# Attention value products: fp16 pairs with the queries stationary, or fp32 with the values stationary in four column tiles

### What does this kernel compute?

```python
x = x + tanh(g_xattn) * attention(layernorm(x), ctx, ctx)   # softmax(q k^T / 4, window 64) v, then Wo
x = x + tanh(g_ffn)   * experts(layernorm(x))               # top 2 of 8 by the gate, weighted sum
```

### What was edited?

Values (with 16 constant columns beside them, so that a head is 32 wide) and probabilities are held in fp32, each in one tile. Each matmul has one head's values stationary (128 x 32) and 64 queries moving, and four heads go to four groups of 32 output partitions. The output then has heads on partitions and queries along the free axis. ScalarE copies it to SBUF (`oT`), TensorE transposes it back per 128 queries, and VectorE divides once per 128 queries. The second exponential, the two low parts of the probabilities, and the low part of the values are gone.

```diff
-        vv = sb("vv", [P, 2, 2, TP, H, V1], F16)
-        pf = sb("pf", [P, 2, 2 * 512])
-        pr = sb("pr", [P, 3, 2, 2 * 512], F16)
+        vv = sb("vv", [P, 2, TP, H, VW])
+        pf = sb("pf", [P, 3, 2 * 512])
+        oT = sb("oT", [P, 2, 512])
...
-                for hh in range(HH):
-                    for n, (a, b) in enumerate(PASSES):
-                        mm = pe.matmul(ps[:, 6 + half, hh * 2 * V1:(hh + 1) * 2 * V1],
-                                       pr[:, u % 3, a, hh * P:(hh + 1) * P], vv[:, b, :, c, HH * half + hh, :],
-                                       start=n == 0, stop=n == 2)
+                for quad in range(HH // 4):
+                    for par in range(2):
+                        col = (2 * half + quad) * P + par * BLK
+                        for j in range(4):
+                            hh = 4 * quad + j
+                            mm = pe.matmul(ps[VW * j:VW * (j + 1), 6 + c % 2, col:col + BLK], vv[:, par, c, HH * half + hh, :],
+                                           pf[:, u % 3, hh * P + par * BLK:hh * P + (par + 1) * BLK],
+                                           start=True, stop=True)
...
+            def turn_values(i, c):
+
+                pe.wait_ge(s_oc, TP * i + c + 1)
+                for n in range(4):
+                    mm = pe.transpose(ps[:, 6 + c % 2, n * P:(n + 1) * P], oT[:, c % 2, n * P:(n + 1) * P], ident[:, :])
+                mm.then_inc(s_ot, 1)
...
+                    if u == 7:
+                        turn_values(i, 2)
                     values(i, u)
+                    if u in (3, 5):
+                        turn_values(i, u // 2 - 1)
                 if more:
                     for k in range(KC):
                         ctx_transposes(i + 1, k)
-                pe.wait_ge(s_a, 2 * TP * (i + 1))
+                turn_values(i, TP - 1)
+                pe.wait_ge(s_a, TP * (i + 1))
...
-                act.activation(pr[:, u % 3, 0, :], src, ACT.Exp, scale=1.0 / SC).then_inc(s_ph, 1)
-                if u >= 2:
-                    act.wait_ge(s_pl[u % 2], TP * i + u // 2)
-                act.activation(pf[:, u % 2, :], src, ACT.Exp, scale=1.0 / SC).then_inc(s_pf, 1)
+                act.activation(pf[:, u % 3, :], src, ACT.Exp, scale=1.0 / SC).then_inc(s_pf, 1)
+
+            def copy_values(i, c):
+                act.wait_ge(s_av, 2 * TP * i + 2 * c + 2)
+                after(act, s_ot, TP * i + c - 1)
+                act.activation(oT[:, c % 2, :], ps[:, 6 + c % 2, :], ACT.Copy).then_inc(s_oc, 1)
...
-                dve.reciprocal(rden[:, half, :], o[:, :, 1, DK]).then_inc(s_rd, 1)
-                dve.wait_ge(s_rd, 2 * TP * i + u + 1)
-                for r in range(2):
-                    rows = slice(r * BLK, (r + 1) * BLK)
-                    a = dve.tensor_tensor(
-                        att[rows, c, half * P:(half + 1) * P].rearrange("p (h d) -> p h d", h=HH),
-                        o[rows, :, r, 0:DK],
-                        rden[rows, half, :].unsqueeze(2).to_broadcast([BLK, HH, DK]), ALU.mult)
-                a.then_inc(s_a, 1)
+                dve.reciprocal(rden[:, c % 2, :], o[:, :, DK]).then_inc(s_rd, 1)
+                dve.wait_ge(s_rd, TP * i + c + 1)
+                dve.tensor_tensor(att[:, c, :].rearrange("p (h d) -> p h d", h=H), o[:, :, 0:DK],
+                                  rden[:, c % 2, :].unsqueeze(2).to_broadcast([P, H, DK]), ALU.mult).then_inc(s_a, 1)
...
-            def probs_low(i, u):
-
-                if u >= 3:
-                    pool.wait_ge(s_av, 2 * TP * i + u - 2)
-                pool.wait_ge(s_pf, 2 * TP * i + u + 1)
-                pool.tensor_tensor(pr[:, u % 3, 1, :], pf[:, 0, :], pr[:, u % 3, 0, :], ALU.subtract).then_inc(s_pl[0], 1)
```

More of the change, by code:

```diff
@@ L46, in flamingo_layer @@
     NB = S // BLK
-    V1 = DK + 1
+    VW = 2 * DK
     NEB = E * D // 512
@@ L116, in flamingo_layer @@
         epst = sb("epst", [P, TP])
-        rden = sb("rden", [P, 2, HH])
+        rden = sb("rden", [P, 2, H])
         lg = sb("lg", [P, TP, E])
@@ L152, in flamingo_layer @@
         s_qh, s_ql, s_kh, s_kl = sem("q_hi"), sem("q_lo"), sem("k_hi"), sem("k_lo")
-        s_vh, s_vl = sem("v_hi"), sem("v_lo")
+        s_vc = sem("v_copied")
         n_st, n_v2 = sem("stacked"), sem("v_shifted")
@@ L157, in flamingo_layer @@
         s_mt, s_mh, s_ml = sem("max_transposed"), sem("max_hi"), sem("max_lo")
-        s_st, s_ph, s_pf = sem("scores_t"), sem("probs_hi"), sem("probs")
-        s_pl = [sem("probs_lo_pool"), sem("probs_lo_vector")]
+        s_st, s_pf = sem("scores_t"), sem("probs")
         s_av, s_a = sem("av_product"), sem("att_done")
+        s_oc, s_ot = sem("av_copied"), sem("av_turned")
         s_at, s_ah, s_al = sem("att_transposed"), sem("attT_hi"), sem("attT_lo")
@@ L300, in shift_v @@
             def shift_v(i):
-                sp.wait_ge(s_vl, 2 * (i + 1))
-                sp.dma_start(vv[BLK:P, :, 0, :, :, :], vv[0:BLK, :, 1, :, :, :]).then_inc(n_v2, 16)
-                sp.dma_start(vv[0:BLK, :, 0, 1:TP, :, :], vv[BLK:P, :, 1, 0:TP - 1, :, :]).then_inc(n_v2, 16)
+                sp.wait_ge(s_vc, 2 * (i + 1))
+                sp.dma_start(vv[BLK:P, 0, :, :, :], vv[0:BLK, 1, :, :, :]).then_inc(n_v2, 16)
+                sp.dma_start(vv[0:BLK, 0, 1:TP, :, :], vv[BLK:P, 1, 0:TP - 1, :, :]).then_inc(n_v2, 16)
             def max_rows(i, half):
@@ L489, in first_pass @@
                 if g in (2, 3):
-                    pe.wait_ge(s_vl, 2 * i + g - 1)
+                    pe.wait_ge(s_vc, 2 * i + g - 1)
                 if g >= 4:
@@ L527, in values @@
                 c, half = divmod(u, 2)
-                pe.wait_ge(s_pl[u % 2], TP * i + u // 2 + 1)
+                pe.wait_ge(s_pf, 2 * TP * i + u + 1)
                 if u == 0:
                     pe.wait_ge(n_v2, 32 * (i + 1))
-                if u == 1:
+                if u == 2:
                     pe.wait_ge(s_ml, 2 * (i + 1))
-                if u >= 2:
-                    pe.wait_ge(s_a, 2 * TP * i + u - 1)
-                for hh in range(HH):
-                    for n, (a, b) in enumerate(PASSES):
-                        mm = pe.matmul(ps[:, 6 + half, hh * 2 * V1:(hh + 1) * 2 * V1],
-                                       pr[:, u % 3, a, hh * P:(hh + 1) * P], vv[:, b, :, c, HH * half + hh, :],
-                                       start=n == 0, stop=n == 2)
-                mm.then_inc(s_av, 1)
+                if u >= 4 and half == 0:
+                    pe.wait_ge(s_a, TP * i + c - 1)
+                for quad in range(HH // 4):
[6 more added lines that the diff above has]
+                                           start=True, stop=True)
+                mm.then_inc(s_av, 1)
+            def turn_values(i, c):
[3 more added lines that the diff above has]
+                mm.then_inc(s_ot, 1)
             def output_projection(i):
@@ L734, in v_high @@
                     after(act, s_av, 2 * TP * i)
-                high(vv[:, 0, 1, 2 * q:2 * q + 2, :, 0:DK], ps[:, 6 + q, :].rearrange("p (t h d) -> p t h d", t=2, h=H),
-                     s_v, 2 * i + q + 1, s_vh)
+                high(vv[:, 1, 2 * q:2 * q + 2, :, 0:DK], ps[:, 6 + q, :].rearrange("p (t h d) -> p t h d", t=2, h=H),
+                     s_v, 2 * i + q + 1, s_vc)
             def copy_gates(j):
@@ L777, in batch @@
                     exponentials(i, u)
+                    if u % 2:
+                        copy_values(i, u // 2 - 1)
+                copy_values(i, TP - 1)
                 if more:
@@ L951, in gates @@
                 if more:
-                    v_low(i + 1, 1)
                     for g in range(FIRST_MAXIMA):
@@ L983, in k_low, with normalise_att @@
                         bias=qkbs[:, 1, j:j + 1])
[L985 to L992, removed]
-                dve.reciprocal(rden[:, half, :], o[:, :, 1, DK]).then_inc(s_rd, 1)
-                dve.wait_ge(s_rd, 2 * TP * i + u + 1)
-                for r in range(2):
-                    rows = slice(r * BLK, (r + 1) * BLK)
-                    a = dve.tensor_tensor(
-                        att[rows, c, half * P:(half + 1) * P].rearrange("p (h d) -> p h d", h=HH),
-                        o[rows, :, r, 0:DK],
-                        rden[rows, half, :].unsqueeze(2).to_broadcast([BLK, HH, DK]), ALU.mult)
-                a.then_inc(s_a, 1)
+            def normalise_att(i, c):
+                o = ps[:, 6 + c % 2, :].rearrange("p (h v) -> p h v", v=VW)
+                dve.wait_ge(s_ot, TP * i + c + 1)
+                dve.reciprocal(rden[:, c % 2, :], o[:, :, DK]).then_inc(s_rd, 1)
+                dve.wait_ge(s_rd, TP * i + c + 1)
+                dve.tensor_tensor(att[:, c, :].rearrange("p (h d) -> p h d", h=H), o[:, :, 0:DK],
+                                  rden[:, c % 2, :].unsqueeze(2).to_broadcast([P, H, DK]), ALU.mult).then_inc(s_a, 1)
             def max_low(i, half):
@@ L1007, in max_low @@
                     scale=1.0 / SC)
-            def probs_low(i, u):
```

(26 more changed lines are left out.)

### What did one profiled run look like?

The page is one execution under the profiler, slowest core; times in us unless marked ns, Lnnn a source line. Parts: engine busy times, 40 slices in busy tenths (PEclk is TensorE's granted clock), DMA queues, the critical chain, the costliest instruction groups (busy, mean ns, idle before and its releaser), DMA issues.

```text
span 516.9 us, 16313 instructions
## 1 busy us (share of the span) xinstructions
PE 438.5 (85%) x6552; PEld 275.7 (53%) x6552; DVE 402.4 (78%) x920; ACT 279.6 (54%) x474; POOL 267.7 (52%) x230
## 2 busy tenths in 40 slices
PE   3557698898979897998979897998989898996697
PEld 2345675466635564566635564566536564564343
DVE  3858788779876988778886988788886998676645
ACT  4435834496427843496427752596428752593240
POOL 3011601487147934586147934496157934494274
PEclk9998779999989998999989998999989998997889
DMA  6582007310632008120632018110722027000001
GB/s 165 189 211 87 5 5 180 84 54 14 148 94 84 10 22 221 28 76 13 156 85 84 10 46 197 50 54 13 170 70 87 7 61 184 15 12 22 1 10 42
DMA packets 38141, 39.63 MB, mean 77 GB/s; under 512 B 4409, under 2 KB 34017, under 8 KB 38113
## 3 DMA queue, kind: packets, MB, share of 16 engines
q1 hardware_dynamic: 37264, 39.24, 28.1%
q10 hardware_dynamic: 848, 0.00, 0.1%
HBM read 11.69 MB, written 4.19 MB: 31 GB/s over the span
## 4 chain that ended last, share of the span: by engine, by line
PE 41%; DVE 16%; POOL 14%; DMA 9%; ACT 7%; SPq 6%; issue 6%; POOLq 0%; DVEq 0%; ACTq 0%
PE ps L478 23%; POOL pr L1234 8%; DMA q_op<-qs 8%; PE ps L537 5%; PE ps L497 4%; SPq L297 4%; PE ps L381 4%; POOL e_in L1217 3%; PE ps L521 3%; DVE st L908 2%; DVE res L1062 2%; SPq L282 2%; DVE mx L930 2%; DVE pr L864 2%; ACT cT L684 1%
## 5 line engine op out<-in xcount | busy, mean ns | idle before, releaser
L478 PE MATMUL ps<-eT,y2T 128*128 128x512 f16 x768 | 195.6, 396 | 1.8 <-DVE ls L942 0.8
L478 PEld LDWEIGHTS ps<-eT,y2T 128*128 128x128 f16 x768 | 69.9, 101 | 78.1 <-issue 13.9
L719 ACT ACTIVATE e_in<-ps,gs 128x256 f32<-128x256 f32 x184 | 75.2, 467 | 50.1 <-PE ps L478 49.8
L1234 POOL TENSOR_TENSOR pr<-pf,pr 128x1024 f16<-128x1024 f32 x32 | 69.5, 2172 | 35.6 <-ACT pf L754 35.6
L930 DVE TENSOR_REDUCE mx<-ps 128x4 f32<-128x384 f32 x128 | 63.2, 547 | 11.2 <-PE ps L497 11.0
L537 PE MATMUL ps<-vv,pr 128*128 128x34 f16 x1536 | 49.8, 180 | 24.3 <-POOL pr L1234 20.3
L751 ACT ACTIVATE pr<-ps 128x1024 f16<-128x1024 f32 x64 | 65.0, 1015 | 6.1 <-PE ps L521 6.1
L537 PEld LDWEIGHTS ps<-vv,pr 128*128 128x128 f16 x1536 | 45.2, 97 | 39.6 <-POOL pr L1234 30.1
L754 ACT ACTIVATE pf<-ps 128x1024 f32<-128x1024 f32 x64 | 65.0, 1015 | 2.1 <-POOL pr L1234 1.2
L864 DVE TENSOR_TENSOR pr<-pf,pr 128x1024 f16<-128x1024 f32 x32 | 50.7, 1585 | 12.9 <-ACT pf L754 12.7
L497 PE MATMUL ps<-k_op,q_op 128*32 128x96 f16 x2048 | 37.5, 219 | 18.6 <-DMA q_op<-qs 18.6
(11 more groups left out here) (127 smaller groups left out, 690.1 us busy)
## 6 DMA issues: line engine op xcount, KB each, us to landing
k_op<-ks SPq DMA_DIRECT2D x48, 256.0 KB
q_op<-qs SPq DMA_DIRECT2D x24, 256.0 KB
c_in<-in_ctx SPq DMA_DIRECT2D x8, 512.0 KB, 4.6
x_in<-in_x SPq DMA_DIRECT2D x8, 512.0 KB, 3.7
out<-acc SPq DMA_DIRECT2D x32, 128.0 KB, 1.7
vv<-vv SPq DMA_DIRECT2D x8, 272.0 KB, 3.3
e_in<-in_L_ffn_expert_w SPq DMA_DIRECT2D x1, 2048.0 KB, 14.1
vv<-vv SPq DMA_DIRECT2D x8, 204.0 KB, 3.4
```

Of the source, the lines that this page charges most:

```text
L478: mm = pe.matmul(ps[:, bank, :], y2T[:, a, k, t * P:(t + 1) * P], eT[:, w, k, e * 512:(e + 1) * 512], start=m == 0, stop=m == 5)
L719: a = act.activation(tmp[:, t % 3 % 2, e, q * D:(q + 1) * D], ps[:, expert_bank(j, t, e), q * D:(q + 1) * D], ACT.Copy, scale=gs[:, t, 2 * ...
L1234: pool.tensor_tensor(pr[:, u % 3, 1, :], pf[:, 0, :], pr[:, u % 3, 0, :], ALU.subtract).then_inc(s_pl[0], 1)
```

### How fast was the old version?

| Quantity | Value |
|---|---|
| Median of three runs (range) | 516.59 us (516.12 to 516.78) |
| Profiled execution: own time, span | 518.67 us, 516.9 us |
| TensorE busy, mean granted clock | 438.5 us (85%), 0.947 |
| VectorE busy | 402.4 us (78%) |
| ScalarE busy | 279.6 us (54%) |
| GpSimd busy | 267.7 us (52%) |
| Share of GpSimd's low part (line 1234) in the chain that ended last | 8% |

### Faster or slower?

Change in run time: +5.5%.

The changed kernel took 544.59 us (median of four runs, 542.67 to 547.29) against 516.4 us: a ratio of 1.0549, 95% interval 1.0498 to 1.06, so 5% slower. The profiled execution has a span of 541.7 us, 24.8 us more than before.

What follows compares the result with a forecast made beforehand. TensorE's own work was taken to bound the value stage: -2.3 + 1.6 + 1.8 + 1.0 = +2.1 us per batch, 17 us for eight, less perhaps 3 us in the first, gives 531 us, 506 to 585 in 8 cases of 10.

Steps and rivals of the forecast that it cites:

- What the gaps could give back: Value stage: dropping GpSimd's subtractions and one of two exponentials returns at most TensorE's gaps, about 2.3 us per batch.
- the fp32 products: Value stage: 16 fp32 products replace 24 fp16 ones, 0.8 us per unit against 0.60, 1.6 us more per batch.
- the way to a faster kernel: Value products: fp32 column tiles nearly keep fp16 pace, 0.4 us per unit, end about 506 us; faster given 0.2.
- the prediction's 590 us: Value products: tiles don't overlap, 16 products of about 110 ns make 1.8 us per unit; no separate chance given.
- Turning and the end of a batch: After the value products: 16 fp32 transposes add 1.8 us; reciprocal and multiplication behind a turn add about 1.0 us per batch.
- the prediction's sum: Per batch: -2.3 + 1.6 + 1.8 + 1.0 = +2.1 us, 17 us for eight; with the first batch's return, 531 us.
- The first batch: First batch, with no expert products to fill TensorE: perhaps 3 us back.

### Why was the prediction right on the direction and wrong on the cause?

The prediction said 531 us (506 to 585), slower, because TensorE's work in the value stage would grow by 2.1 us a batch. The time, 544.59 us, lies in the range, and the kernel is slower, but not for that reason: that the number came near is luck, a sum 18 us too high against a loss of 31 us that it did not have.

- **Main cause of the outcome.** TensorE's code for one loop iteration grew from 1685 to 1842 instructions, because each fp32 product stands in it as two matmuls with two weight loads (32 a unit in place of 24) and the turns came on top. From each of the five jumps back on it had to be fetched anew, nine packets of 256 instructions an iteration where the kernel before fetched none in its loop. TensorE stood still for the first of them: five gaps of 5.1 to 5.6 us, 27.1 us, and slow expert products behind them. With the same code written out without a loop, the changed kernel took 513.44 us, 31.2 us less. The kernel before, lengthened by 78 narrow products a batch to 1841 instructions, got such gaps too (3.4 to 4.0 us) and took 541.06 us. Written out without being lengthened it took 517.29 us, no different from its loop. The prediction counted only how long instructions run, never how many stand in the loop; that is the step that was missing.
- **What the gaps could give back: right.** The prediction held that removing GpSimd's subtraction could return no more than TensorE's gaps, 2.3 us a batch. It put 24.3 us of waiting in the whole span down to GpSimd; 20.3 us were that, and 4.0 us waits for VectorE's subtraction, which went too. TensorE is now busy 22.58 of 22.60 us in that stage, and its waits in front of the value products fell from 24.3 to 2.6 us in the whole span.
- **Mis-sized: the fp32 products.** They were taken at 0.8 us a unit against 0.60 us for the fp16 ones, 1.6 us more per batch. They take 0.58 us (32 matmuls at 18 ns), so they cost nothing more. This is halfway to what the prediction named as the way to a faster kernel (0.4 us a unit, 506 us). Four column tiles did run side by side: 64 columns in 18 ns are 3.5 a ns, where an expert product over the whole array runs at 2.2. So the prediction's 590 us, for tiles that don't overlap, was out of reach.
- **Turning and the end of a batch: about right.** Four turns (the transposes back) of 0.44 to 0.59 us come to 2.1 us a batch (predicted 1.8). The turn, reciprocal and multiplication at the end stand in the chain for 1.2 us, of which 0.8 us is behind the turn (predicted 1.0).
- **The sum without the jump.** With these sizes the prediction's sum is -2.3 + 0 + 2.1 + 0.8 = +0.6 us a batch; the traces show +0.4 us (23.99 against 23.57 us). The first batch, for which 3 us were expected back, gave 4.2 us (46.20 instead of 50.40 us from its first score product to that of batch 1), and 4.7 us with the loop written out in both kernels. So without the fetch the changed kernel takes 513 us, and the prediction's sum for that, 531 us, was 18 us too high; the fetch, which it did not have, cost 31 us, so that the measured time is 14 us above it.

Part of each gap belongs to the change in another way: the fp32 values make the shift by 64 rows larger (896 KB a batch instead of 476 KB), and it is in flight when the code is fetched: the packet that TensorE waits for starts 2.5 to 2.8 us into the gap. With the shift held back it starts 0.7 to 1.2 us into it, and the gaps fell from 27.1 to 18.3 us. The whole time did not fall, 546.97 us, because the shift then met a later packet: TensorE stopped a second time in each iteration, 8.5 us in the five.

The exact number of instructions that still fits was not measured; for this loop at this place in the code it lies between 1685 and 1841, and where the loop begins relative to the fetched blocks may matter too. The changed kernel with its loop reaches batch 1 at 81.28 us, 3.8 us sooner than with the loop written out; this is not the change but the preparation, which ends at 35.09 us in one trace and at 39.28 us in the other. Why that varies is open.

### What carries over to other kernels?

Where an engine runs a long loop body, count its instructions, weight loads and the doubled matmuls of fp32 among them, before and after a change: a body that is no longer kept costs a gap at every jump back (here 3.4 to 5.6 us) that no count of busy time shows. The signs are a gap marked "issue" at the loop's first instruction, once per jump, and packets in the instruction queue in every iteration, where the loop that was kept had none. A large transfer in flight when a packet is due makes the stop longer, here by 1.8 us. Writing the loop out is a quick test, and here it was also a cure.

### What did the runs show of the hardware that was not expected?

- Jumping back over a loop body of 1841 or 1842 instructions held TensorE up for 3.4 to 4.0 us, and for 5.1 to 5.6 us while a larger DMA of the kernel was in flight. Only one packet of 256 instructions comes in the gap; it takes 1.0 to 1.4 us, and 1.6 to 1.8 us more pass before the first product. A body of 1685 instructions was jumped back over without a gap and without a packet.
- The granted clock is low for longer with the gap. TensorE first does 48 narrow products after a wait, at a granted clock of 1.00; in the gap behind them the mean is 0.56 over the 5.60 us in which it does nothing. In the kernel before, without a gap, the clock falls at the same place, but in the chain shown for it only the first expert product ran at the lower level, here two. The six matmuls of 512 columns behind the gap took 2.72 us, 1.1 columns per ns, as at the 1.2 GHz level; the usual 1.40 us is 2.2 columns per ns, near the 2.4 GHz level. The windows row of the gap in the kernel after, whose last three columns are granted clock, DMA share and GB/s:

```profile
203.61:209.21 5.60, 0.00 (x0) 0.03 (x1) 3.77 (x10) 0.00 (x0) 3.07 (x4) 0.56 0.58 143
```

- fp32 products in four column tiles of 32 keep up with fp16 ones over the whole array: 16 products, 32 matmuls of 64 columns, in 0.58 us, against 24 matmuls of 34 columns in 0.60 us.
- GpSimd's additions of 128x512 fp32 became faster without being touched, from 1526 to 1266 ns, while VectorE and GpSimd had less to do beside them; what of that slowed them before was not tried.
